# Six transformer layers on one Trainium2 core: every engine's instructions in another order, an item spread over five steps

## The chip, the cores and the metric

The kernel runs on all 8 cores of one Trainium2 chip. Each core takes one sequence of the batch and computes the whole model for it; the cores do not exchange anything in the part that is changed. The metric is the device time of the slowest core in microseconds (us). Of the kernel before there are three timed runs, from 1069.57 to 1070.65 us with a median of 1069.77 us, and one profiled execution of 1072.86 us. The five engines are named as the profile names them: PE (TensorE, with its weight loads as PEld), DVE (VectorE), ACT (ScalarE), POOL (GpSimd) and SP (the queue that issues DMAs).

## The reference

A sequence of 512 tokens of width 128 passes four stages, with a normalisation behind each. The second stage, six layers of local attention and a gated feed-forward part, is the one whose order is changed:

```
def attn_layer(x, Wqkv, qs, ksc, Wo):
    q, k, v = jnp.split(x @ Wqkv, 3, -1)            # 16 heads of 64
    q = l2norm(q) * qs;  k = l2norm(k) * ksc
    q = q * cos * scale + rotate_half(q) * sin * scale
    k = k * cos * inv + rotate_half(k) * sin * inv
    out = local_attention(q, k, v)                  # windows of 32 keys and the 32 before
    return out @ Wo
def ffn_layer(x, g, bln, W1, b1, W2, b2):
    xn = (x - mu) / jnp.sqrt(var + 1e-05) * g + bln
    a, gate = jnp.split(xn @ W1 + b1, 2, -1)
    return a * gelu(gate) @ W2 + b2
for i in range(DEPTH):                              # 6
    x = attn_layer(shift_tokens(x), ...) + x
    x = ffn_layer(shift_tokens(x), ...) + x
```

The first stage is a filter over 40 tokens, the third a gated recurrence over the tokens (two layers, one token after the other), the fourth a mixture of experts. They are not touched, save that the third stage's preparation for its first two units of tokens, called the entry here, is computed inside the block of the layers.

## The kernel before

The 512 tokens are four units of 128, one for each partition. One unit in one layer is an item, so there are 24 items: item i is unit i mod 4 of layer i // 4. All tiles lie in SBUF and PSUM; weights come by DMA a layer ahead.

What an item does, by the names of the functions, is this. DVE's `shift_unit` makes the shifted x in two parts (four instructions, L1011 and L1014). PE's `project_qk` computes q and k in four blocks of 512 columns (j = 0 to 3, L541), and `project_v` v in two. Per block, ACT's `square` and DVE's `squares` and `floors` and POOL's `root` give the heads' norms, while DVE's `rotate` (L1030, L1036) and POOL's `add` (and, for k, `norm`) apply the rotary tables. `turn_qk` (four transpositions of 128x128, L571) and ACT's `copy_qk` bring q and k to the layout of `scores` (four quarters of four heads). DVE's `maximum` and `offset`, ACT's `exponentials`, DVE's `invert` and the two `normalise` of DVE and of POOL (L481) make the softmax. `turn_p` and `copy_p` transpose it, `values` and `copy_o` apply it to v, `output` (L652) multiplies by Wo. Then `attended` adds the residual and shifts it (L1109, L1113). The feed-forward part begins with a chain of small links over all engines: `mean` (PE, L660), `centre` (DVE, L1122), `centred_square` (ACT), `variance` (PE, L667), `epsilon` (DVE), `ln_root` (POOL), `diagonal` (DVE, L1136), `spread` (PE, L674), `scaling` (DVE), `affine` (ACT). It goes on with `gates` (L682), `ups` (L694), `gelu`, `hidden` and `ffn_output` (L704), and DVE's `ended` (L1163) writes x.

An item's unit must be written by `ended` before the same unit's item of the next layer can be shifted, four items later. So four items are in flight. Each engine runs its own list of instructions in order. That list is written out by hand: a loop over steps `s`, in which every function is called once with a lag, and works on item `s - lag`. Instructions of different engines are tied by semaphores alone (`wait_ge`, `then_inc`). What comes first on an engine is therefore decided by the place in this list, and an instruction that waits holds up all behind it on its engine.

Two banks of PSUM take the transpositions in turn. `group` counts which of them a transposition uses, from the table `GROUPS`, which repeats the order of the eight turns in PE's list with their lags:

```
GROUPS = [("t", 1, LAG_S), ("t", 2, LAG_S), ("p", 0, LAG_AV), ("p", 1, LAG_AV),
          ("t", 3, LAG_S), ("p", 2, LAG_AV), ("p", 3, LAG_AV), ("t", 0, 0)]
```

At the last unit of a layer `next_weights` splits the next layer's qkv weights into a high and a low part, six blocks of 512 columns, on ACT (L815) and on DVE (L990), and POOL's `table_of` (L899) multiplies the rotary tables by the layer's scales.

The entry (class `Entry`) handles the units u = 0 and 1 after the last layer. For each it sums (DVE L148), centres (PE L154, ACT L158 and L162) and normalises twice (PE L167 and L184, DVE L172, L180, L189 and L197, POOL L176), then computes a candidate (PE L202) and two tanh (ACT). Behind its step loop POOL prepares the tile `b3` of the experts (L971 to L984). The block then ends on all engines, and the third stage begins (PE L1464).

## Time and profile before

| what | us |
|---|---|
| median of three runs | 1069.77 |
| profiled execution | 1072.86 |
| its span, first to last instruction of the slowest core | 1071.0 |
| PE, DVE, ACT, POOL busy | 919.5, 863.6, 670.6, 434.2 |
| first `ended` (DVE L1163) | 126.2 |
| twenty-first `ended`, the last layer's first unit | 601.24 |
| last `ended` | 672.17 |
| first PE instruction of the third stage | 672.86 |

The execution's time is 1.9 us longer than its span. The spans of the eight cores lie between 1065.7 and 1071.0 us. A step is read here from one `ended` to the next. Busy times in one stretch are read against its length; an engine that is busy for all of it has no idle time, and one that isn't may wait for others. TensorE's granted clock is a share of its full speed: 1.00 is 2.4 GHz and 0.50 is 1.2 GHz.

### The profile page before, as it was taken

The page shows a single profiled execution, that of the slowest core. Times are in us where ns is not written, and L with a number is a line of the kernel's source. Part 1 is how long each engine was busy: PE and PEld are TensorE (multiplying, and loading weights), DVE is VectorE, ACT ScalarE, POOL GpSimd, SP SyncE. Part 2 cuts the span into 40 slices and gives each one's busy share as a digit, 9 for nine tenths or more (in the row PEclk, how much of TensorE's full clock was granted, in tenths as well). Part 3 has the DMA queues.
Part 4 walks back from the last instruction along what each step waited for, and adds up shares of the span by engine and source line. Part 5 has one row for each costly group of instructions (what it writes and reads, how often), then busy time and mean ns, then how long its engine had stood idle before and what let it go on. Part 6 is the DMA issues. An engine that isn't in the chain of part 4 may idle for free. (4 is left out here: it accounts for less than half of the span.)

```text
span 1071.0 us, 37844 instructions; the slowest of 8 cores (1065.7 to 1071.0 us)
## 1 busy us (share of the span) xinstructions
PE 919.5 (86%) x14714; PEld 735.7 (69%) x14714; DVE 863.6 (81%) x3554; ACT 670.6 (63%) x2474; POOL 434.2 (41%) x366
## 2 busy tenths in 40 slices
PE   7388999999999999999999886678878877778686
PEld 3156878878887887888788675566666666666563
DVE  7288888787788878787888722799999999999765
ACT  0136878877888888788888653455455455555433
POOL 0268677766766766677767602100000000000112
PEclk9669999989999999899999979655555555555589
DMA  3202011110201121020102000100000000000000
GB/s 107 70 10 75 21 53 28 60 53 12 76 11 54 23 73 52 12 75 12 53 14 78 11 1 1 29 5 4 3 5 4 4 4 5 4 4 5 3 0 10
DMA packets 16546, 30.10 MB, mean 28 GB/s; under 512 B 4056, under 2 KB 7408, under 8 KB 16368
## 3 DMA queue, kind: packets, MB, share of 16 engines
q1 hardware_dynamic: 16368, 27.68, 9.1%
q8 instruction: 117, 1.92, 0.7%
q14 instruction: 61, 0.50, 0.2%
HBM read 21.12 MB, written 0.26 MB: 20 GB/s over the span
## 5 line engine op out<-in xcount | busy, mean ns | idle before, releaser
L1754 DVE TENSOR_SCALAR sb_rec_scaled_w<-sb_keep_lru_w,sb_rec_state 128x128 f32<-128x128 f32 x1024 | 246.5, 281 | 1.6
L796 ACT ACTIVATE sb_lay_prob<-ps_lay_bankS,sb_lay_nmax,sb_lay_rn 128x128 f32<-128x128 f32 x384 | 171.6, 468 | 2.9 <-DVE sb_lay_nmax L1088 2.4
L541 PE MATMUL ps_lay_bankA<-sb_keep_wqkv,sb_lay_xs 128*128 128x512 f32 x432 | 143.0, 442 | 26.6 <-DVE sb_keep_wqkv L990 14.8
L912 POOL TENSOR_TENSOR sb_lay_rn<-sb_lay_floor,sb_keep_power 128x8 f32<-128x8 f32 x96 | 158.0, 1646 | 6.9 <-DVE sb_lay_floor L1068 4.5
L1800 DVE TENSOR_TENSOR_SCAN sb_rec_state<-sb_rec_factor,sb_rec_state 128x2 f32<-128x2 f32 x1024 | 143.7, 160 | 12.3 <-ACT sb_rec_factor L1660 4.4
L920 POOL TENSOR_TENSOR sb_lay_rot<-sb_lay_rot,sb_lay_rotb 128x512 f32<-128x512 f32 x96 | 123.4, 1286 | 31.7 <-DVE sb_lay_rotb L1036 31.7
L608 PE MATMUL ps_lay_bankS<-sb_lay_kT,sb_lay_qT 64*128 64x128 f32 x768 | 114.8, 291 | 0.0
L608 PEld LDWEIGHTS ps_lay_bankS<-sb_lay_kT,sb_lay_qT 64*128 64x128 f32 x768 | 96.0, 193 | 27.2 <-issue 27.2
L759 ACT ACTIVATE sb_lay_sq<-ps_lay_bankA 128x512 f32<-128x512 f32 x96 | 58.3, 608 | 73.5 <-PE ps_lay_bankA L541 73.5
L481 POOL TENSOR_TENSOR sb_lay_prob<-sb_lay_prob,sb_lay_rsum 128x512 f32<-128x512 f32 x48 | 50.4, 1050 | 132.5 <-DVE sb_lay_rsum L1096 132.5
L541 PEld LDWEIGHTS ps_lay_bankA<-sb_keep_wqkv,sb_lay_xs 128*128 128x128 f32 x432 | 74.5, 200 | 40.3 <-issue 15.1
L1447 PE MATMUL ps_keep_a0even<-sb_rec_factor,sb_rec_scaled_w 128*32 128x1 f32 x2040 | 72.5, 201 | 29.5 <-ACT sb_rec_factor L1660 6.4
L1447 PE MATMUL ps_keep_a0odd<-sb_rec_factor,sb_rec_scaled_w 128*32 128x1 f32 x2048 | 73.0, 202 | 26.1 <-DVE sb_rec_scaled_w L1754 4.8
L1660 ACT ACTIVATE sb_rec_factor<-ps_keep_a0even 128x1 f32<-128x1 f32 x256 | 43.8, 171 | 74.3 <-PE ps_keep_a0even L1447 74.2
L1660 ACT ACTIVATE sb_rec_factor<-ps_keep_a0odd 128x1 f32<-128x1 f32 x256 | 43.8, 171 | 71.3 <-PE ps_keep_a0odd L1447 71.1
L1447 PEld LDWEIGHTS ps_keep_a0even<-sb_rec_factor,sb_rec_scaled_w 128*32 128x32 f32 x2040 | 51.5, 140 | 52.1 <-DVE sb_rec_scaled_w L1754 30.8
L1447 PEld LDWEIGHTS ps_keep_a0odd<-sb_rec_factor,sb_rec_scaled_w 128*32 128x32 f32 x2048 | 52.0, 141 | 48.4 <-DVE sb_rec_scaled_w L1754 33.3
L796 ACT ACTIVATION_READ_ACCUMULATOR sb_lay_prob<-ps_lay_bankS,sb_lay_nmax,sb_lay_rn 128x1 f32 x384 | 82.0, 214 | 0.0
L1077 DVE TENSOR_REDUCE sb_lay_smax<-ps_lay_bankS 128x4 f32<-128x512 f32 x96 | 65.1, 678 | 19.6 <-PE ps_lay_bankS L617 15.7
L1447 PE MATMUL ps_rec_a1odd<-sb_rec_factor,sb_rec_scaled_w 128*32 128x1 f32 x2048 | 72.3, 200 | 4.7 <-ACT sb_rec_factor L1660 4.4
L1447 PE MATMUL ps_rec_a1even<-sb_rec_factor,sb_rec_scaled_w 128*32 128x1 f32 x2040 | 72.1, 201 | 0.9 <-ACT sb_rec_factor L1660 0.5
L1730 POOL TENSOR_TENSOR sb_rec_base<-sb_keep_x,sb_keep_xn 128x256 f32<-128x256 f32 x2 | 1.7, 837 | 175.1 <-DVE sb_rec_state L1800 175.1
(348 smaller groups left out, 2231.7 us busy)
## 6 DMA issues: line engine op xcount, KB each, us to landing
sb_keep_wraw<-att_wqkv SPq DMA_DIRECT2D x36, 256.0 KB, 6.7
...
```

Source lines behind the costliest of these rows:

```text
L481: eng.tensor_tensor(prob[:, heads, :], prob[:, heads, :], rsum[:, heads].unsqueeze(2).broadcast_to([P, HQ, P]), ALU.mult).then_inc(done, 1)
L541: last = pe.matmul(bank[:, :], xs[a][:, i % 2, :], wqkv[c][:, j, :], start=(n == 0), stop=(n == 2))
L608: last = pe.matmul(bank[:, k * P:(k + 1) * P], qT[rows, pair, :], kT[rows, pair, i % 2, :], start=False, stop=k == HQ - 1 and u == 0, skip ...
L759: act.activation(sq[:, j % 2, :], bankA[j % 2][:, :], ACT.Square).then_inc(sq_done, 1)
L796: last = act.activation(prob[:, place, :], bankS[q % 2][:, k * P:(k + 1) * P], ACT.Exp, bias=nmax[:, place:place + 1], scale=rn[:, i % 2, ...
L912: pool.tensor_tensor(rn[:, i % 2, j, :], floor[:, i % 2, j, :], keep["power"][:, 0:1].broadcast_to([P, HB]), ALU.pow).then_inc(rn_done, 1)
L920: pool.tensor_tensor(rot[:, i % 2, j, :], rot[:, i % 2, j, :], rotb[:, j % 2, :], ALU.add).then_inc(added, 1)
L1077: dve.tensor_reduce(smax[:, heads], bankS[q % 2][:, :].rearrange("p (h e) -> p h e", e=P), AX.X, ALU.max, negate=True).then_inc(smax_done, 1)
L1447: last = pe.matmul(out[m:m + COLS, :], weights[:, m:m + COLS], src, start=start, stop=stop, skip_group_check=True)
L1660: act.activation(factor[n][:, 1, t:t + 1], column(n, t), ACT.Sigmoid, scale=-1.0).then_inc(kept_scaled[n], 1)
L1754: dve.tensor_scalar(scaled_w[n][:, t % 2, :], w[:, W_HF[n], :], v[n][:, t:t + 1], None, ALU.mult).then_inc(kept_scaled[n], 1)
L1800: dve.tensor_tensor_scan(state[n][:, BEFORE:TO, t + 1], factor[n][:, :, t], state[n][:, V:TO + 1, t], 0.0, ALU.mult, ALU.add).then_inc(v_d ...
```

## The change

The calls in the step loops of PE, ACT, POOL and DVE stand in another order and with other lags; the functions called are the same, and so are tiles, banks and the arithmetic. The lags are counted anew for each engine (PE from 4 to 8, ACT from 3 to 7, POOL from 4 to 7, DVE from 0 to 4), so that an item takes part in five consecutive steps of an engine's list, where there were four. `next_weights` and `table_of` follow with their own lags. The entry's calls are spread over the steps by lags of 6 to 11. `GROUPS` has the new order, `copies` counts the transpositions' copies, and `two_before` says what a transposition has to wait for in its bank. `act_tanh` waits for the tanh of the unit before.

```
-    LAG_S, LAG_AV, LAG_WO = 1, 2, 3
+    LAST_LAG = 11
...
-            u = s - (ITEMS - UNITS + LAG_WO + 1)
+            u = s - lag - (ITEMS - UNITS)
...
-            return range(ITEMS + LAG_WO + 1)
+            return range(ITEMS + LAST_LAG)
...
-        GROUPS = [("t", 1, LAG_S), ("t", 2, LAG_S), ("p", 0, LAG_AV), ("p", 1, LAG_AV),
+        GROUPS = [("t", 3, 6), ("p", 2, 7), ("p", 3, 7), ("t", 0, 5),
+                  ("t", 1, 5), ("t", 2, 5), ("p", 0, 6), ("p", 1, 6)]
...
+        def copies(name, j, i):
+            at, s = place(name, j, i)
+            before = sum(min(max(s - lag, 0), ITEMS) for a, _, lag in GROUPS if a != "u")
+            return before + sum(item(s, lag) is not None for a, _, lag in GROUPS[:at] if a != "u")
...
-                need(pe, t_out, n - 1)
+                if two_before(name, j, i):
+                    pe.wait_ge(*two_before(name, j, i))
...
     def act_tanh(self, act, u):
         act.wait_ge(self.cand_in, u + 1)
+        need(act, self.tn_done, u)
```

DVE around `ended` and `shift_unit`, in an ordinary step, before (`sb_keep_x` is the layers' x, `sb_lay_xs` what `shift_unit` writes, `rsum` is of `invert`, `smax` and `nmax` are of `maximum` and `offset`, `vtok` is of `copy_v`):

```order
L1163 SCALAR_TENSOR_TENSOR sb_keep_x<-ps_lay_bankW,sb_lay_vec,sb_lay_xa 128x128
L1030 TENSOR_TENSOR sb_lay_rot<-ps_lay_bankA,sb_lay_tab 128x512
L1036 TENSOR_TENSOR sb_lay_rotb<-ps_lay_bankA,sb_lay_tab 128x8x32 x2
L1096 RECIPROCAL sb_lay_rsum<-sb_lay_psum 128x4
L1077 TENSOR_REDUCE sb_lay_smax<-ps_lay_bankS 128x4
L1061 TENSOR_REDUCE sb_lay_ss<-sb_lay_sq 128x8
L1096 RECIPROCAL sb_lay_rsum<-sb_lay_psum 128x4
L1088 TENSOR_TENSOR sb_lay_nmax<-sb_lay_smax,sb_lay_rn 128x4
L1011 CAST sb_lay_xs<-sb_keep_x 64x128 x2
L1014 TENSOR_TENSOR sb_lay_xs<-sb_keep_x,sb_lay_xs 64x128 x2
L1052 COPY sb_lay_vtok<-ps_lay_bankA 128x512 x2
```

and the same place now (L1194 is `ended`, L501 `normalise`, L1099 `floors`, L1042 and L1045 `shift_unit`):

```order
L1083 COPY sb_lay_vtok<-ps_lay_bankA 128x512
L1194 SCALAR_TENSOR_TENSOR sb_keep_x<-ps_lay_bankW,sb_lay_vec,sb_lay_xa 128x128
L501 TENSOR_TENSOR sb_lay_prob<-sb_lay_prob,sb_lay_rsum 128x512
L1099 TENSOR_SCALAR sb_lay_floor<-sb_lay_ss 128x8
L1042 CAST sb_lay_xs<-sb_keep_x 64x128 x2
L1045 TENSOR_TENSOR sb_lay_xs<-sb_keep_x,sb_lay_xs 64x128 x2
L1108 TENSOR_REDUCE sb_lay_smax<-ps_lay_bankS 128x4
```

Between `ended` and `shift_unit` stood a rotation, two `invert`, a `maximum`, a `squares` and an `offset`; now there are one `normalise` and one `floors`. On PE `ffn_output` was followed by `project_v`, `values`, `project_v`, `scores`, `output` and `project_qk` j = 0; now it is followed by `values`, `project_v`, two `turn_qk` and `project_qk` j = 0.

DVE around `epsilon` (L1129, now L1160) and `diagonal` (L1136, now L1167), in an ordinary step, before:

```order
L1030 TENSOR_TENSOR sb_lay_rot<-ps_lay_bankA,sb_lay_tab 128x512
L1036 TENSOR_TENSOR sb_lay_rotb<-ps_lay_bankA,sb_lay_tab 128x8x32 x2
L1129 TENSOR_SCALAR sb_lay_var<-ps_lay_bankW 128x1
L1136 TENSOR_SCALAR sb_lay_diag<-sb_keep_ident,sb_lay_rstd 128x128
L1061 TENSOR_REDUCE sb_lay_ss<-sb_lay_sq 128x8
```

and now:

```order
L1108 TENSOR_REDUCE sb_lay_smax<-ps_lay_bankS 128x4
L1160 TENSOR_SCALAR sb_lay_var<-ps_lay_bankW 128x1
L1119 TENSOR_TENSOR sb_lay_nmax<-sb_lay_smax,sb_lay_rn 128x4
L1127 RECIPROCAL sb_lay_rsum<-sb_lay_psum 128x4
L1167 TENSOR_SCALAR sb_lay_diag<-sb_keep_ident,sb_lay_rstd 128x128
L1092 TENSOR_REDUCE sb_lay_ss<-sb_lay_sq 128x8 x2
L1175 TENSOR_TENSOR sb_lay_z<-sb_lay_yc,ps_lay_bankW 128x128
```

`epsilon` and `diagonal` stood next to each other and now have an `offset` and an `invert` between them. On POOL `ln_root` stood between a `normalise` and a `root`, and now it stands between an `add` and a `normalise`. On PE `variance` and `spread` had a `turn_qk`, `values` and a `turn_p` between them, and now a `turn_qk`, `project_qk` j = 3 and `values`.

DVE at the entry of unit 0 (L172, L180, L189, L197 are of the entry, with `sb_lay_in_` in the names), before:

```order
L172 TENSOR_SCALAR sb_lay_in_var<-ps_lay_bankA 128x1
L1109 TENSOR_TENSOR sb_lay_xa<-sb_keep_x,ps_lay_bankW 128x128
L1113 COPY sb_lay_xs<-sb_lay_xa 64x128 x2
L481 TENSOR_TENSOR sb_lay_prob<-sb_lay_prob,sb_lay_rsum 128x512 x2
L990 TENSOR_TENSOR sb_keep_wqkv<-sb_keep_wraw,sb_keep_wqkv 128x512 x2
L180 TENSOR_SCALAR sb_lay_in_diag<-sb_keep_ident,sb_lay_in_rstd 128x128
L1122 TENSOR_TENSOR sb_lay_yc<-sb_lay_xs,ps_lay_bankW 128x128
L1077 TENSOR_REDUCE sb_lay_smax<-ps_lay_bankS 128x4
L189 TENSOR_TENSOR sb_keep_x<-sb_lay_in_yc,ps_lay_bankA 128x128
L1096 RECIPROCAL sb_lay_rsum<-sb_lay_psum 128x4
L1088 TENSOR_TENSOR sb_lay_nmax<-sb_lay_smax,sb_lay_rn 128x4
```

and now, from the last item's `scaling` on:

```order
L1175 TENSOR_TENSOR sb_lay_z<-sb_lay_yc,ps_lay_bankW 128x128
L1185 SCALAR_TENSOR_TENSOR sb_lay_h<-ps_lay_bankO,sb_lay_vec,sb_lay_gl 128x128 x3
L1194 SCALAR_TENSOR_TENSOR sb_keep_x<-ps_lay_bankW,sb_lay_vec,sb_lay_xa 128x128
L172 TENSOR_SCALAR sb_lay_in_var<-ps_lay_bankA 128x1
L180 TENSOR_SCALAR sb_lay_in_diag<-sb_keep_ident,sb_lay_in_rstd 128x128
L189 TENSOR_TENSOR sb_keep_x<-sb_lay_in_yc,ps_lay_bankA 128x128
L172 TENSOR_SCALAR sb_lay_in_var<-ps_lay_bankA 128x1
L180 TENSOR_SCALAR sb_lay_in_diag<-sb_keep_ident,sb_lay_in_rstd 128x128
L197 SCALAR_TENSOR_TENSOR sb_keep_xn<-sb_keep_x,sb_keep_gain,ps_lay_bankA 128x128
```

The entry's links stood among the instructions of the layers' items. On DVE all of them but the sums now come behind the last `ended` (L1194), those of unit 1 behind those of unit 0. On POOL the four roots of the entry (L176) stood between the items' instructions, and now they stand in a row behind the last `ln_root`, directly ahead of the preparation of `b3`.

## Rows read from the trace of the kernel before

**Rows 1.** Windows: stretch, its us; busy PE, PEld, DVE, ACT, POOL; clock, DMA, GB/s.

```profile
294.69:317.76 23.07, 23.07 (x227) 19.31 (x227) 18.90 (x54) 19.63 (x56) 16.21 (x14) 1.00 0.05 12
317.76:343.45 25.69, 23.78 (x227) 19.24 (x226) 23.00 (x56) 20.77 (x58) 18.53 (x15) 1.00 0.19 55
219.39:249.69 30.30, 28.39 (x227) 22.97 (x226) 23.56 (x56) 20.95 (x58) 19.06 (x15) 0.83 0.16 47
601.24:636.41 35.17, 27.49 (x224) 22.37 (x224) 14.58 (x41) 18.88 (x57) 9.53 (x10) 0.76 0.04 9
636.41:658.56 22.15, 15.39 (x150) 13.36 (x150) 8.14 (x28) 12.53 (x41) 3.61 (x5) 0.92 0.00 1
658.56:672.17 13.61, 8.56 (x72) 7.36 (x72) 2.97 (x11) 2.28 (x6) 5.41 (x15) 0.87 0.00 1
```

**Rows 2.** Timeline of PE, boundary step: start, us, what [idle before <-releaser].

```profile
326.92 0.49 PE L660 MATMUL ps_lay_bankW<-sb_lay_xs,sb_keep_mean 128*128 128x128 f32 x2 [0.84 <-DVE sb_lay_xs L1113]
...
331.56 0.96 PE L541 MATMUL ps_lay_bankA<-sb_keep_wqkv,sb_lay_xs 128*128 128x512 f32 x3 [0.83 <-DVE sb_lay_rotb L1036]
```

**Rows 3.** Timeline of DVE, the same boundary step.

```profile
324.18 2.69 DVE L1113 COPY sb_lay_xs<-sb_lay_xa 64x128 f32<-64x128 f32 x2
...
328.10 2.13 DVE L990 TENSOR_TENSOR sb_keep_wqkv<-sb_keep_wraw,sb_keep_wqkv 128x512 fp32r<-128x512 f32 x2
```

**Rows 4.** Timeline of POOL, the same boundary step.

```profile
324.40 2.37 POOL L899 TENSOR_TENSOR sb_lay_tab<-sb_keep_table,sb_lay_scale 128x1024 f32<-128x1024 f32 x1
```

**Rows 5.** Timeline of DVE, an ordinary step.

```profile
274.31 0.47 DVE L1011 CAST sb_lay_xs<-sb_keep_x 64x128 fp32r<-64x128 f32 x2
274.81 0.60 DVE L1014 TENSOR_TENSOR sb_lay_xs<-sb_keep_x,sb_lay_xs 64x128 fp32r<-64x128 f32 x2
...
277.89 1.10 DVE L1113 COPY sb_lay_xs<-sb_lay_xa 64x128 f32<-64x128 f32 x2
...
279.02 1.29 DVE L481 TENSOR_TENSOR sb_lay_prob<-sb_lay_prob,sb_lay_rsum 128x512 f32<-128x512 f32 x2
...
286.77 0.29 DVE L1136 TENSOR_SCALAR sb_lay_diag<-sb_keep_ident,sb_lay_rstd 128x128 f32<-128x128 f32 x1 [0.67 <-POOL sb_lay_rstd L939]
...
294.11 0.35 DVE L1163 SCALAR_TENSOR_TENSOR sb_keep_x<-ps_lay_bankW,sb_lay_vec,sb_lay_xa 128x128 f32<-128x128 f32 x1 [1.40 <-PE ps_lay_bankW L704]
```

**Rows 6.** Timeline of PE, an ordinary step.

```profile
277.85 0.60 PE L571 MATMUL ps_keep_a0odd<-sb_keep_ident,sb_lay_rot 128*128 128x128 f32 x4
278.28 0.60 PE L571 MATMUL ps_keep_a0even<-sb_keep_ident,sb_lay_rot 128*128 128x128 f32 x4
...
293.14 0.94 PE L704 MATMUL ps_lay_bankW<-sb_lay_h,sb_lay_w 128*128 128x128 f32 x6
293.83 0.94 PE L541 MATMUL ps_lay_bankA<-sb_keep_wqkv,sb_lay_xs 128*128 128x512 f32 x3
294.69 0.39 PE L638 MATMUL ps_lay_bankO<-sb_lay_pT,sb_lay_vtok 128*64 128x96 f32 x4
...
295.96 0.96 PE L541 MATMUL ps_lay_bankA<-sb_keep_wqkv,sb_lay_xs 128*128 128x512 f32 x3
```

**Rows 7.** Timeline of PE, the last item's lone normalisation.

```profile
663.58 0.49 PE L660 MATMUL ps_lay_bankW<-sb_lay_xs,sb_keep_mean 128*128 128x128 f32 x2 [0.89 <-DVE sb_lay_xs L1113]
...
664.79 0.38 PE L667 MATMUL ps_lay_bankW<-sb_keep_mean,sb_lay_ysq 128*128 128x1 f32 x2 [0.72 <-ACT sb_lay_ysq L829]
...
666.37 0.49 PE L674 MATMUL ps_lay_bankW<-sb_lay_diag,sb_keep_ones 128*128 128x128 f32 x2 [1.20 <-DVE sb_lay_diag L1136]
...
667.76 1.65 PE L682 MATMUL ps_lay_bankW<-sb_lay_xn,sb_lay_w 128*128 128x128 f32 x6 [0.91 <-ACT sb_lay_xn L840]
```

**Rows 8.** Timeline of POOL, the end of the layers.

```profile
665.95 0.29 POOL L971 CAST sb_keep_b3part<-sb_keep_b 128x128 bf16<-128x128 f32 x1
...
668.38 2.90 POOL L984 TENSOR_TENSOR sb_keep_b3pick<-sb_keep_b3part,sb_keep_own 128x128 bf16<-128x128 bf16 x8
```

**Rows 9.** The page's costliest groups: busy, mean ns, idle before.

```profile
L481 POOL TENSOR_TENSOR sb_lay_prob<-sb_lay_prob,sb_lay_rsum 128x512 f32<-128x512 f32 x48 | 50.4, 1050 | 132.5 <-DVE sb_lay_rsum L1096 132.5
```

More of the change, by code:

```diff
@@ L625, in values @@
                 u = i % UNITS
-                pe.wait_ge(t_out, max(group("p", 2 * half + k, i) for k in range(2)) + 1)
+                pe.wait_ge(t_out, max(copies("p", 2 * half + k, i) for k in range(2)) + 1)
                 pe.wait_ge(vmix_in[i % 2], 32 * (i // 2 + 1))
@@ new lines, in _ @@
+                copy_qk(s, 3, 5)
+                next_weights(s, (2, 3), 4)
+                gelu(s, 0, 7)
+                gelu(s, 1, 7)
+                gelu(s, 2, 7)
+                copy_p(s, 2, 6)
+                copy_p(s, 3, 6)
+                exponentials(s, 1, 5)
+                next_weights(s, (4, 5), 4)
+                copy_qk(s, 0, 4)
+                copy_o(s, 1, 6)
+                u = entering(s, 10)
+                if u is not None:
+                    entry.act_copy(act, u)
@@ new lines, in _ @@
+                square(s, 0, 3)
+                exponentials(s, 2, 5)
+                copy_qk(s, 1, 4)
+                copy_qk(s, 2, 4)
+                next_weights(s, (0, 1), 3)
+                u = entering(s, 10)
+                if u is not None:
+                    entry.act_square_x(act, u)
+                square(s, 1, 3)
+                u = entering(s, 11)
+                if u is not None:
+                    entry.act_tanh_tanh(act, u)
+                copy_p(s, 0, 5)
+                copy_p(s, 1, 5)
@@ L1196, in _ @@
-                offset(s, 3, lag=LAG_S + 1)
+                squares(s, 2, 1)
+                scaling(s, 4)
+                invert(s, 3, 3)
+                rotate(s, 2, 1)
+                u = entering(s, 9)
+                if u is not None:
+                    entry.dve_floor(dve, 2 * u + 1)
+                next_weights(s, (4, 5), 2)
+                floors(s, 1, 1)
+                u = entering(s, 9)
+                if u is not None:
+                    entry.dve_diag(dve, 2 * u + 1)
@@ L1197, in _ @@
+                u = entering(s, 9)
+                if u is not None:
+                    entry.dve_normed(dve, u)
+                rotate(s, 3, 1)
+                maximum(s, 1, 2)
+                hidden(s, 0, 4)
+                invert(s, 0, 2)
+                hidden(s, 1, 4)
+                hidden(s, 2, 4)
+                offset(s, 1, 2)
+                copy_v(s, 0, 1)
+                ended(s, 4)
+                normalise(s, 0, 2)
+                u = entering(s, 8)
                 if u is not None:
@@ L1233, in _ @@
-                floors(s, 2)
-                hidden(s, 2)
-                next_weights(s, (0, 1))
-                ended(s)
-                rotate(s, 3)
+                copy_v(s, 1, 1)
+                squares(s, 3, 1)
+                invert(s, 1, 2)
+                maximum(s, 3, 2)
+                normalise(s, 1, 2)
+                floors(s, 3, 1)
+                squares(s, 0, 0)
+                attended(s, 3)
+                rotate(s, 0, 0)
+                offset(s, 3, 2)
+                centre(s, 3)
```

342 lines of the change are left out of this document (154 added, 188 removed).

## The prediction

> **What bounds the kernel now.** I read the busy table and the 40 slices first: only the first 60% of the span, the layers, is touched, so the rest (one serial chain on VectorE and ScalarE) stays. Then I cut the layers into steps, from one `ended` (the write of an item's x, DVE L1163) to the next. In an ordinary step TensorE is busy 23.07 of 23.07 us at granted clock 1.00, while VectorE has 18.9, ScalarE 19.6 and GpSimd 16.2 [rows 1]: TensorE is the bound and has no idle time to give back. An order cannot shorten these steps by more than what it changes in the spacing of TensorE's own instructions.
>
> The gain has to come from the other steps. The first is the layer boundary, five of them. There VectorE (23.0) and ScalarE (20.8) also split the next layer's weights, and the step takes 25.69 us, 2.62 more than the ordinary one [rows 1]. TensorE's waits say where: 0.84 us before the mean (L660) for VectorE's `xs2` copies, 0.83 us before `project_qk` j=2 (L541) for `rotate` [rows 2]. Behind both stands VectorE: its two copies took 2.69 us instead of 1.10, because GpSimd's table multiplication of 2.37 us ran beside them, and the two weight splits behind them 2.13 [rows 3 to 5]. Two of the five boundaries are dearer: 30.30 us with a mean clock of 0.83, so part of the step ran at the lower level (1.2 instead of 2.4 GHz) after those same waits; that is 4.61 us more than 25.69.
>
> The second is the drain. From the twenty-first `ended` (601.24) to the last, three steps take 35.17, 22.15 and 13.61 us, together 70.93, with TensorE busy only 27.5, 15.4 and 8.6 [rows 1]. Two of them carry the entry of the recurrence (two RMS/LN chains per unit of 128 tokens), each link queued between the layers' instructions on all engines.
>
> **The change part by part.** The multiset of instructions per item stays, so TensorE's 23.07 us stay too.
>
> *Steady steps.* What can differ is the spacing of TensorE's blocks: a transposition group of four is charged 0.43 us behind a projection (277.85 to 278.28) [rows 6], and what stands in front of it changes for several of the eight groups a step. I set up the new sequence with the spacings of like neighbours of before and get 23.16 us, 0.1 more: 0.1 x 23 steps = +2 us. Bounds: one group that costs half of itself more or less, +-0.2 per step, so -2 to +7 us.
>
> The other question is whether TensorE waits in the new order. I walked through one step, putting each wait against its producer. The three tightest:
> (a) `shift_unit` of the next item. It now stands right behind `ended`: `ended` 0.35, one `normalise` 0.65 (half of 1.29), a floor, casts 0.47, subtractions 0.60 = 2.1 us [rows 5]. `ended` starts 0.97 us after the first matmul of `ffn_output` (293.14 to 294.11) [rows 5, 6]. On TensorE `project_qk` j=0 comes after `ffn_output` and `project_v` (1.55 us together, 293.14 to 294.69), `values` (1.27) and two transposition groups (0.86) = 3.7 us [rows 6]. Needed 3.1, there 3.7: margin 0.6.
> (b) The mean behind `attended`. Between `output` and the mean stand three transposition groups and a projection (0.86, 293.83 to 294.69), 3 x 0.43 + 0.86 = 2.15 us [rows 6]; `attended` needs about 0.3 for the sum plus the 1.10 of the copies [rows 5]: margin 0.5 to 0.7.
> (c) `spread` behind `variance`. Of the lone chain this link takes 1.58 us (664.79 to 666.37) [rows 7]; between them now stand a transposition group, a projection and `values`, 0.43 + 0.86 + 1.27 = 2.6, and the variance's own short time: margin 1.0.
> All other waits (scores on the copies and exponentials, turns on GpSimd's adds and norms, the alternation of banks) come out with 1 us or more. So I take no new wait: 0, with 0.5 us a step, the size of the smaller margins, as the far end (+12).
>
> *Boundaries.* ScalarE's and VectorE's splits of the six weight blocks now lie at three places over two steps, and `attended` no longer runs beside the table multiplication: that stands behind the third add, and `attended` meets a root of 128x8 elements at most. VectorE's split of blocks 0 and 1 comes just before `diagonal`, which can push `spread` by up to 2.13 - 1.0 = 1.1 us. I take the 2.62 gone: 5 x 2.62 = -13; with 1.1 left each time, -8. The two stretches at the lower clock followed waits of TensorE; without these I take both gone, 2 x 4.61 = -9; far ends: 0, or -9.
>
> *Drain.* VectorE now does each link of the entry behind the last `ended`, as the order shows; the three steps are free of it. The last interval was a lone chain and stays at 13.6. For the first I take the ordinary 23.07 less the five projections that no longer come (5 x 0.86) = 19; for the second 15, near the last and far below 22.15, because its TensorE work (15.39 with the entry's in it) fills it. Sum 47.6, and 3 more for a lower clock at the end: 50.6 instead of 70.9, -20.
>
> The entry then stands alone, in series: unit 0 from `dve_floor` on, then all of unit 1, since its deviation needs unit 0's candidate read. By the lone chain's links [rows 7] (matmul to the next matmul over centre and square 1.21, over floor, root and diagonal 1.58, over scaling and ScalarE 1.39): 1.2 + 1.39 + 1.58 + about 1.8 (to unit 1's deviation, an estimate: such a link and a tanh) + 1.21 + 1.58 + 1.39 + 1.2 (to the last root) = 11.3 us. And a thing that is easy to miss: GpSimd's preparation of `b3` (665.95 to 671.28, 5.33 us [rows 8]) ran beside the last item; now it is queued behind the fourth entry root, so it lies after everything, and the stage ends with its slowest engine. 11.3 + 5.3 + 0.7 at a lower clock = 17.3, where 0.7 us lay before: +16.6. The drain nets -20 + 17 = -3 (bounds: -10 if the middle steps shrink to TensorE's own busy time, +8 if the second stays at 22 us).
>
> *Fill.* The first item's chain is as long as before, and TensorE's queue begins alike: 0, +-4.
>
> Sum: +2 - 13 - 9 - 3 = -23 against the profiled execution of 1072.86 us (span 1071.0, 1.9 around it), so 1049.9. The runs' median is 1069.77, 3.1 below that execution; I carry the difference over: **1046.5 us**.
>
> **A rule against it.** GpSimd and VectorE collide: beside a 128x1024 GpSimd instruction the two copies took 2.69 us [rows 3, 4]. In the new order `diagonal` is issued when GpSimd has just gone from `ln_root` to a `normalise` of 1.05 us [rows 9]; before it takes 0.29 with nothing of that size beside it [rows 5]. If it is held for that instruction, link (c) takes 1.58 + 1.05 = 2.6 of the 2.6 and a little that it has.
> The Trainium skill (SBUF — State Buffer, "Who interferes with whom") says that copies, casts and tensor_scalar instructions of VectorE can take a port pair shared with GpSimd, and that whoever comes second is blocked for the whole instruction; by that rule `diagonal` is held each time, and the trace agrees for the copies.
>
> **The rivals.**
> 1. *Collision in every step* (the `diagonal` case above): next to nothing is left, and whatever else is late then shows as a wait. With 0.3 us a step, 23 x 0.3 = 7: 1053. For: the copies' 2.69. Against: 2.6 still fits.
> 2. *Slower: `shift_unit` late in every step.* Place: `project_qk` j=0 behind `ended`, `normalise`, casts, on a loop that every item goes round. Where a 128x512 GpSimd instruction holds the casts, the 0.6 margin becomes a wait of about 0.5 us (1.05 - 0.6), 23 x 0.5 = 12; and as two of five stalled steps lost 4.61 us to the clock, 9 of 23 would cost 42 more: 1046.5 + 54 = 1100. Without the clock's part it decides from 1 us per step (23 of gain / 23 steps), with it from 0.2. Against: at that place GpSimd is waiting for a floor that stands behind `ended`.
> 3. *The drain loses*: entry and `b3` cost their 17, and the middle steps stay bound by ScalarE's exponentials, net +8 rather than -3: 1058.
> 4. *The boundaries stay*: the splits are as much work as before, VectorE's 23.0 us fill the step wherever they lie; only steady steps and drain are left, +2 - 3, so 1069: no change.
>
> **How the numbers follow.** Forecast 0.50, rival 1 0.14, rival 2 0.12, rival 3 0.16, rival 4 0.08. A difference under 0.2% (2.1 us) is about what the measurement cannot tell from none. Faster: forecast, rivals 1 and 3, and 0.03 of rival 4, whose sum lies a hair under the old time, = 0.83; same: the rest of rival 4 = 0.05; slower: rival 2 = 0.12. Low end: steady -2 instead of +2, drain -10 instead of -3, fill -4: 1031.5. High end: boundaries -8 instead of -13, drain +8 instead of -3: 1062.5. Range 1031 to 1063, which leaves out rival 2 and most of rival 4.
>
> **What would show it.** Right: TensorE busy throughout ordinary steps near 23.2 us; no wait over 0.3 us at the mean and at `project_qk` j=2 in a boundary step; clock 1.00 from the fill to the drain; the last `ended` some 20 us earlier relative to the twenty-first; then 16 to 19 us in which only entry links and GpSimd's `b3` run. Wrong: a TensorE wait that comes back in every step (behind `shift_unit`, `attended` or `diagonal`), a lower clock inside the layers, or a second drain step still above 20 us.

## The result, and the profile after

The changed kernel takes 1040.58 us (median of 4 runs, 1040.06 to 1044.01) where the kernel before, in 4 runs beside it, takes 1070.0 (1069.57 to 1070.65): ratio 0.9731, 95% interval 0.971 to 0.9753. The profiled execution took 1040.90 us, its span is 1038.9. The prediction was 1046.5 with a range of 1031 to 1063: faster, and in the range, 5.9 us too high. Here and below, runs over 1.5% above the fastest of their kernel, in which some cores had a lower granted clock than the rest, are left out of the medians and ratios.

Cut at the same events, the two spans compare so:

| stretch | before, us | after, us | difference | predicted |
|---|---|---|---|---|
| start to the first projection | 54.85 | 52.47 | -2.4 | 0 |
| first projection to the first `ended` (fill) | 71.38 | 66.16 | -5.2 | 0 +-4 |
| first to twenty-first `ended` | 475.01 | 452.06 | -22.95 | +2 -13 -9 = -20 |
| last three intervals of `ended` | 70.93 | 50.27 | -20.7 | -20 |
| last `ended` to the third stage | 0.68 | 18.68 | +18.0 | +17 |
| third stage | 398.1 | 399.3 | +1.1 | 0 |

The spans differ by 32.1 us and the medians by 29.4, as the profiled execution of the kernel before lies 3 us above its median and that of the changed kernel 0.3.

The windows of the changed kernel between those events (columns: window, its length, each engine's busy us with its instructions, TensorE's granted clock, DMA share, GB/s), answering [rows 1]: first the fill, then all steps together, the four steps that make up one layer, the three of the drain, and the tail behind the last `ended`.

```profile
52.47:118.63 66.16, 58.80 (x446) 45.72 (x453) 61.22 (x147) 43.30 (x123) 53.91 (x41) 0.90 0.15 39
118.63:570.69 452.06, 443.15 (x4287) 378.74 (x4340) 385.28 (x1052) 386.87 (x1091) 336.94 (x265) 1.00 0.16 44
299.49:322.47 22.98, 22.53 (x225) 19.26 (x226) 20.45 (x57) 20.83 (x62) 17.50 (x14) 1.00 0.21 62
322.47:343.96 21.49, 21.04 (x198) 18.10 (x203) 18.02 (x51) 17.65 (x50) 16.10 (x13) 1.00 0.06 14
343.96:366.55 22.59, 22.28 (x217) 18.94 (x221) 18.25 (x51) 19.60 (x60) 16.09 (x13) 1.00 0.28 89
366.55:389.93 23.38, 22.81 (x228) 19.47 (x233) 20.59 (x54) 19.31 (x54) 17.96 (x14) 1.00 0.06 13
570.69:591.36 20.67, 19.54 (x211) 16.82 (x215) 10.96 (x32) 17.28 (x52) 9.56 (x8) 1.00 0.06 13
591.36:606.78 15.42, 13.37 (x139) 11.84 (x142) 7.02 (x22) 11.08 (x34) 2.60 (x3) 0.89 0.01 2
606.78:620.96 14.18, 9.50 (x76) 8.30 (x76) 3.17 (x12) 2.62 (x8) 0.54 (x1) 0.79 0.00 1
620.96:639.64 18.68, 7.31 (x20) 5.05 (x21) 3.32 (x13) 2.16 (x9) 7.06 (x19) 0.50 0.00 0
```

The same cut of the kernel before, for its fill and its steps together:

```profile
54.85:126.23 71.38, 63.77 (x449) 48.83 (x450) 59.78 (x142) 42.95 (x121) 54.91 (x41) 0.84 0.12 36
126.23:601.24 475.01, 465.46 (x4341) 385.13 (x4340) 390.70 (x1051) 389.91 (x1091) 337.15 (x266) 0.98 0.15 42
```

Read the clock column first: 0.98 over all steps before (two dips), 1.00 after. Then the lengths: a layer's four steps now take 22.98, 21.49, 22.59 and 23.38 us and come back to within some 0.1 us of that in all five rounds of four; the step that was 25.69, or 30.30 with the lower clock, is gone from the list. The three steps that were undisturbed before (21.49, 22.9 and 23.07, together 67.46) are 21.5, 22.59 and 23.37 now, together 67.46 again.

TensorE's waits between the first and the twenty-first `ended` (columns: who waited for whom, us in total, times, longest), where two of 0.8 us stood at each boundary [rows 2]:

```profile
PE ps_lay_bankS L628 <- issue: 3.1, 19, 0.2
PE ps_lay_bankS L628 <- ACT sb_lay_qT L799: 0.2, 1, 0.2
```

This list holds waits above 0.15 us. The 19 of the first line are no waits: 55 of the 80 matmuls in front of that place (the mask of the scores, L625) are missing from the record, which is also why TensorE's busy sum of 443.15 falls short of 452.06. So another engine makes TensorE wait once, for 0.2 us, in 452 us, and five times for 0.12, as experiment 11 shows. Next, rows of the timeline (start, length, engine and line, what it does, and in brackets its idle time before): `attended`'s copies and what stands beside them and beside the table of the same boundary, then one `diagonal`, then the tail.

```profile
374.42 0.47 DVE L1144 COPY sb_lay_xs<-sb_lay_xa 64x128 f32<-64x128 f32 x2
...
387.04 2.34 POOL L929 TENSOR_TENSOR sb_lay_tab<-sb_keep_table,sb_lay_scale 128x1024 f32<-128x1024 f32 x1
...
387.94 1.46 DVE L1119 TENSOR_TENSOR sb_lay_nmax<-sb_lay_smax,sb_lay_rn 128x4 f32<-128x4 f32 x1
389.32 0.68 DVE L1083 COPY sb_lay_vtok<-ps_lay_bankA 128x512 f32<-128x512 f32 x1
389.93 0.34 DVE L1194 SCALAR_TENSOR_TENSOR sb_keep_x<-ps_lay_bankW,sb_lay_vec,sb_lay_xa 128x128 f32<-128x128 f32 x1
...
403.18 1.04 POOL L501 TENSOR_TENSOR sb_lay_prob<-sb_lay_prob,sb_lay_rsum 128x512 f32<-128x512 f32 x1
...
403.25 1.05 DVE L1167 TENSOR_SCALAR sb_lay_diag<-sb_keep_ident,sb_lay_rstd 128x128 f32<-128x128 f32 x1 [0.49 <-POOL sb_lay_rstd L969]
...
620.96 0.35 DVE L1194 SCALAR_TENSOR_TENSOR sb_keep_x<-ps_lay_bankW,sb_lay_vec,sb_lay_xa 128x128 f32<-128x128 f32 x1 [1.29 <-PE ps_lay_bankW L724]
...
633.46 0.54 POOL L176 TENSOR_TENSOR sb_lay_in_rstd<-sb_lay_in_var,sb_keep_power 128x1 f32<-128x1 f32 x1 [2.76 <-DVE sb_lay_in_var L172]
633.96 0.29 POOL L1002 CAST sb_keep_b3part<-sb_keep_b 128x128 bf16<-128x128 f32 x1
...
636.39 2.90 POOL L1015 TENSOR_TENSOR sb_keep_b3pick<-sb_keep_b3part,sb_keep_own 128x128 bf16<-128x128 bf16 x8
636.76 0.31 ACT L211 ACTIVATE sb_keep_tn<-sb_lay_in_ni 128x128 f32<-128x128 f32 x1
...
639.64 0.77 PE L1500 MATMUL ps_keep_a0even<-sb_keep_ones,sb_keep_bias 128*128 128x128 f32 x2 [3.23 <-PEq L369]
```

The two copies take 0.47 us in a boundary where they took 2.69 [rows 3]. The table multiplication takes its 2.34 us as before [rows 4], but now VectorE's small `offset` (L1119) is what waits beside it, 1.46 us instead of 0.16. That uses up what VectorE had to spare there: `ended` starts 1.08 us after the first matmul of `ffn_output` where it takes 0.97 in the other steps, 0.11 late, and TensorE's `project_qk` does not wait for it. `diagonal` does take 1.05 us beside a `normalise` instead of 0.29 [rows 5]. And at the end the order is as foreseen: the fourth entry root, then `b3`, the last tanh finished (637.07) while `b3` still runs, the third stage behind `b3` at 639.64.

### The profile page after: what moved, and what is told of

It reads as the page before. It is cut to its first block and busy times, and to the rows that moved or that the text cites. A ratio compares the mean times of both kernels' runs of the same rounds, so it can differ in the third digit from the quotient of the medians.

```text
span 1038.9 us, 37781 instructions; the slowest of 8 cores (1034.8 to 1038.9 us)
## 1 busy us (share of the span) xinstructions
PE 890.1 (86%) x14648; PEld 726.0 (70%) x14714; DVE 858.3 (83%) x3554; ACT 668.2 (64%) x2474; POOL 434.1 (42%) x366
## 5 line engine op out<-in xcount | busy, mean ns | idle before, releaser
L561 PE MATMUL ps_lay_bankA<-sb_keep_wqkv,sb_lay_xs 128*128 128x512 f32 x432 | 139.7, 434 | 19.5 <-DVE sb_keep_wqkv L1021 14.8
L628 PE MATMUL ps_lay_bankS<-sb_lay_kT,sb_lay_qT 64*128 64x128 f32 x768 | 110.9, 285 | 10.3 <-issue 3.6
L628 PEld LDWEIGHTS ps_lay_bankS<-sb_lay_kT,sb_lay_qT 64*128 64x128 f32 x768 | 92.5, 187 | 26.0 <-issue 26.0
L1696 ACT ACTIVATE sb_rec_factor<-ps_keep_a0odd 128x1 f32<-128x1 f32 x256 | 43.8, 171 | 70.9 <-PE ps_keep_a0odd L1483 70.8
L1067 DVE TENSOR_TENSOR sb_lay_rotb<-ps_lay_bankA,sb_lay_tab 128x256 f32<-128x256 f32 x192 | 71.3, 412 | 0.0
```

Of the source, the lines that this page charges most:

```text
L561: last = pe.matmul(bank[:, :], xs[a][:, i % 2, :], wqkv[c][:, j, :], start=(n == 0), stop=(n == 2))
L628: last = pe.matmul(bank[:, k * P:(k + 1) * P], qT[rows, pair, :], kT[rows, pair, i % 2, :], start=False, stop=k == HQ - 1 and u == 0, skip ...
L1067: last = dve.tensor_tensor(rotb[:, j % 2, :].rearrange("p (h e) -> p h e", e=DH)[:, :, a:a + H2], part[:, :, c:c + H2], sin, ALU.mult)
L1696: act.activation(factor[n][:, 1, t:t + 1], column(n, t), ACT.Sigmoid, scale=-1.0).then_inc(kept_scaled[n], 1)
```

## The experiments

**1. The entry moved, nothing else.** In the kernel before (with it goes `act_tanh`'s wait of the change, not shown here):

```diff
-            u = s - (ITEMS - UNITS + LAG_WO + 1)
+            u = s - (ITEMS + LAG_WO + 1)
...
-            return range(ITEMS + LAG_WO + 1)
+            return range(ITEMS + LAG_WO + 4)
```

> The kernel before, with the recurrence's entry (units 0 and 1) moved behind the last item's steps on every engine, and nothing else moved; the boundaries keep their order. Theory (the drain is a trade of its own): the three intervals between the last four writes of x fall from 35.2, 22.2 and 13.6 to about 21, 15 and 14 us, and 17 to 19 us of lone entry links and b3 lie behind the last of them; net -3, so 1067 us. The boundary intervals stay at 25.7 us, with the two longer ones at the lower clock. Rival (drain loses): the middle intervals stay above 22 us without the entry, net +8: 1078. Rival (most of the 29 us won came from the drain): net -15 or more, 1055.

Measured 1070.86 us, ratio 1.0008 (0.999 to 1.0025): no difference. Its windows from the twenty-first `ended` to the third stage:

```profile
599.14:620.53 21.39, 20.66 (x212) 16.73 (x212) 12.52 (x34) 18.16 (x53) 8.02 (x8) 1.00 0.06 13
620.53:636.08 15.55, 12.37 (x140) 10.47 (x142) 6.05 (x22) 11.16 (x36) 2.60 (x3) 1.00 0.01 2
636.08:649.56 13.48, 8.45 (x72) 7.25 (x72) 2.97 (x11) 2.29 (x6) 0.55 (x1) 0.87 0.00 1
649.56:669.96 20.40, 8.14 (x25) 5.63 (x25) 3.80 (x15) 2.73 (x11) 7.11 (x19) 0.55 0.00 0
```

The three steps fall to 50.4 us, as in the changed kernel, and 20.4 come back as a tail: -0.8 in the trace. In the old order the drain is a trade that pays for itself and no more; in the changed kernel it comes to -20.7 +18.0, so that nearly all of the 29 us came from elsewhere.

**2 to 4. What the boundary is made of.** From the kernel before, without the five later table multiplications (every layer reads layer 0's table), without the splits of layers 1 to 5 (every layer reads layer 0's weights), and without both (the waits and indices that follow from it are not shown):

```diff
-                if s % UNITS == UNITS - 1 and s + 1 < ITEMS:
-                    table_of(s // UNITS + 1)
```

```diff
                     for j in blocks:
-                        if s - lag < ITEMS - 1 or j < NQK:
+                        if s - lag == ITEMS - 1 and j < NQK:
```

> The kernel before without GpSimd's five later rotary-table multiplications (2.37 us each): every layer turns with layer 0's table, so what is left out is the per-layer scale of queries and keys. Theory (two causes at the boundary, the table's hold on the xs2 copies and the weight splits): the copies take 1.1 us or less instead of 2.69, the wait of 0.84 us before the mean goes, the one before project_qk j=2 stays; 0.8 to 1.3 us less at each of five boundaries, 4 to 6 us, and 9 more if the two stretches at the lower clock go: 1055 to 1066. Rival (the table alone): both waits go, 13 + 9 = 22 us, 1048. Rival (the splits alone): the copies are faster, the interval stays 25.7, 1070.

> The kernel before without the splits of the weights of layers 1 to 5 on ScalarE and VectorE (every layer projects with layer 0's weights; the weights are still loaded, and the last split, for the third stage, stays). Theory (two causes): the wait of 0.83 us before project_qk j=2 goes, the 0.84 us before the mean stays, since the table multiplication still holds the copies; 1.3 to 1.8 us less at each boundary, 6 to 9 us, and 9 more if the lower clock goes: 1052 to 1064. Rival (the splits alone): all of 13 + 9, 1048. Rival (the table alone): 1070.

> The kernel before without the five later table multiplications and without the splits of layers 1 to 5 (every layer computes with layer 0's table and projection weights). Alone, the first took 2.08 us of each boundary step (25.69 to 23.61) and the second 0.90 (to 24.80); together 2.98, more than the 2.62 by which the boundary exceeds an ordinary step. Theory (the two stand in one queue on VectorE and part of each hides behind the other): the boundary step falls to 22.9 to 23.1, the level of the ordinary step, no lower; 20 intervals take 452 to 453 us, as in the changed kernel (452.06), so the new order had nothing left to win there. Rival (they add up): 22.7, and the changed kernel's boundary of 22.97 still holds 0.25 us of the two.

Measured: 1053.13 us (0.9829, 0.9801 to 0.9857) without the tables; without the splits 1059.92 in the profiled execution and 1059.51 in one other, too few for a ratio; 1052.29 (0.9822, 0.9808 to 0.9836) without both. A boundary step of each, in that order, one row from each kernel's windows:

```profile
215.29:238.91 23.62, 22.68 (x224) 19.31 (x226) 20.94 (x55) 20.77 (x58) 16.46 (x14) 1.00 0.20 61
```

```profile
217.63:242.43 24.80, 23.26 (x224) 19.24 (x226) 19.80 (x52) 19.00 (x54) 18.52 (x15) 1.00 0.19 57
```

```profile
216.25:239.32 23.07, 23.07 (x227) 19.31 (x226) 17.69 (x52) 18.88 (x54) 16.21 (x14) 1.00 0.20 62
```

From 25.69 the step falls by 2.07 without the tables, by 0.89 without the splits, and to 23.07 without both: the two overlap (2.96 apart, 2.62 together), and the floor is TensorE's 23.07. Which of them is the larger I had the other way round: the table's hold on VectorE is most of the boundary. In all three the clock is 1.00 in all steps from the first to the twenty-first `ended`; without the tables the wait before the mean is gone and the one before `project_qk` is 0.48 us, without the splits the second is gone and the first is 0.85, and either was enough to lose both dips, on all eight cores. The two waits together do not bring a dip each time: of the eight cores of the kernel before six have two dips and two have one, and in experiment 1 three have none. The steps from the first to the twenty-first `ended` take 455.4, 461.3 and 452.6 us, and 452.06 in the changed kernel: the new order, with all the work in place, is at the level that the old one reaches with tables and splits left out.

**5. `b3` out of the tail.** The changed kernel, with GpSimd's `b3` lines (L1000 to L1015) issued in the step loop behind the last item's `normalise` (`if s == ITEMS + 5:`), where GpSimd waits 10.2 us for the last `ln_root`.

> The changed kernel with GpSimd's preparation of b3 (14 instructions, 5.33 us) issued behind the last item's second normalise, where GpSimd waits 10.2 us for the last ln_root, and not behind the fourth entry root. Theory (the tail ends with b3): ScalarE's last tanh of the entry then ends the stage, at 637.1 instead of b3's 639.3; 2.2 to 2.7 us less, 1038.1 us. Rival (something else holds the start of the third stage): 1040.6, no change, and a wait of the same length at its first instruction.

Measured 1038.63 us (0.9692, 0.967 to 0.9714), 2.0 less than the changed kernel; in the traces the tail is 16.41 us instead of 18.68. `b3` lay behind the last root as the prediction said, but only 2.3 of its 5.3 us are to be won by moving it: the entry's own last links, from that root to the last tanh, lie beside it for 3.1 us.

**6. The entry beside the last two items.** The changed kernel with each link of the entry next to a like link of the layers, unit 0 along item 22, unit 1 along item 23 (40 calls on four engines, two of them shown), `b3` early as in experiment 5, and the candidate in a bank of the scores, so that unit 1's deviation does not wait for unit 0's tanh:

```diff
                 mean(s, 7)
+                if s == ITEMS + 5:
+                    entry.pe_variance(pe, 0)
...
                 spread(s, 8)
...
+                if s == ITEMS + 7:
+                    entry.pe_variance(pe, 3)
...
-        entry = Entry(f, keep, quarter(bankA[0], 0), quarter(bankA[1], 0), quarter(bankA[0], 1))
+        entry = Entry(f, keep, quarter(bankA[0], 0), quarter(bankA[1], 0), quarter(bankS[0], 0))
```

> The changed kernel with the entry's links placed beside like links of the last two items (unit 0 beside item 22's mean, variance and spread, unit 1 beside item 23's), b3 in GpSimd's gap before the last ln_root, and the candidate in a bank of the scores, so that unit 1's deviation no longer waits for unit 0's tanh. Theory (the last two items' steps are chains of latencies with idle engines, so that the entry hides in them): the last three intervals grow by 0.3 to 1 us in all, the tail behind the last write of x falls from 18.7 to 1 to 3 us; 15 us less, 1024 to 1028 us. Rival (links queue behind each other as in the kernel before): intervals of 22 us or more again, 1040 or above.

Measured 1024.29 us (0.9567, 0.9552 to 0.9583): 16 us under the changed kernel, some 2 of which are those of experiment 5; the best of all. Its drain in windows:

```profile
571.55:592.22 20.67, 19.83 (x213) 16.83 (x215) 11.16 (x33) 17.27 (x52) 9.55 (x8) 1.00 0.06 13
592.22:606.72 14.50, 13.01 (x147) 11.36 (x147) 8.63 (x27) 11.64 (x37) 5.39 (x10) 1.00 0.01 2
606.72:621.16 14.44, 11.52 (x88) 10.46 (x88) 4.64 (x19) 3.52 (x11) 4.83 (x12) 0.76 0.00 1
621.16:622.31 1.15, 0.18 (x2) 0.03 (x1) 0.35 (x1) 0.62 (x3) 0.04 (x1) 1.00 0.00 0
```

The steps are no longer than without the entry (49.6 us against 50.3), and 1.15 us of tail is left. So neither of the two orders had to pay for the entry: before, the three steps that carried it took 70.9 us; after, it stood alone for 18.7.

**7 to 10. The margin in front of `project_qk`.** The changed kernel with `shift_unit` later in VectorE's list. Of the first and the second:

```diff
                 floors(s, 2, 1)
-                if s - 0:
-                    shift_unit(s, 0)
                 next_weights(s, (2, 3), 1)
                 maximum(s, 2, 2)
                 offset(s, 2, 2)
+                if s - 0:
+                    shift_unit(s, 0)
                 copy_v(s, 1, 1)
                 squares(s, 3, 1)
```

(the second has the two lines behind `squares(s, 3, 1)`). The third and fourth have `shift_unit` behind `offset` and behind `copy_v(s, 1, 1)`, and `next_weights` moved along behind it.

> The changed kernel with VectorE's shift_unit for the next item behind the third maximum and its offset (0.85 us later). Theory (margin of 0.7 us before project_qk j=0, then a wait): TensorE waits 0.1 to 0.3 us there in each of 23 steps, 2 to 7 us, 1043 to 1048 us; waits this short leave the clock at 1.00. Rival (waits in many steps bring the lower clock, 4.61 us in two of five): up to 42 us more, 1085. Rival (the margin was larger than it looks): 1040.6.

> The changed kernel with shift_unit later still, behind the third maximum, its offset, the second copy of the values and the fourth sum of squares (2.1 to 2.3 us later). Theory: less the margin of 0.7 us, a wait of 1.4 to 1.6 us in each of 23 steps, 32 to 37 us, 1073 to 1078 us if the clock stays at 1.00. Rival (the clock falls after waits of this size, as in the kernel before after 0.8): 4.6 us more in two of five steps or in more, 1115 and above. Rival (other work moves up into the gap): under 1060.

> The changed kernel with shift_unit behind the third maximum and its offset as in after_shift_1, but with the split of weight blocks 2 and 3 behind shift_unit again, so that a boundary step delays it no more than any other. In after_shift_1 the five boundary steps grew by 6.3 to 7.8 us, behind a wait of 2.9, the others by 0.1 to 0.2. Theory (the loss of 40 us lay in the five boundary waits alone, made of the two splits of 0.68 and of subtractions of 1.0 and 1.2 us instead of 0.28 beside GpSimd's norm and add): every step grows by 0.1 to 0.3, the clock stays at 1.00 in the layers, 1043 to 1047 us. Rival (the later place costs it, the splits do not matter): 1075 or more.

> The changed kernel with shift_unit behind the third maximum, its offset and the second copy of the values (1.55 us later), the split of blocks 2 and 3 behind it. Theory (what decides is which GpSimd instruction runs beside it): the subtractions then begin beside GpSimd's norm and add and take about 0.9 and 1.2 us instead of 0.28 each, so that TensorE waits 2.2 to 2.6 us in every step and the clock falls in every step as in after_shift_2: 5 to 6 us a step, 1155 to 1180 us. Rival (only the place in VectorE's queue counts): 1.55 less the margin of 0.7, 0.85 us a step, about 20 us: 1060, or 1060 to 1100 with the lower clock in some steps.

| `shift_unit` behind | us | steps, first to twenty-first `ended` | TensorE's wait in front of `project_qk` j=0 |
|---|---|---|---|
| `floors` (the changed kernel) | 1040.58 | 452.06 | none |
| `offset`, splits behind (1b) | 1046.38 | 456.03 | none over 0.15 |
| `offset`, splits ahead (1) | 1080.99 | 490.66 | 2.92 at the boundary, else none |
| `copy_v`, splits behind (1c) | 1187.58 | 590.25 | 2.65 to 2.78 in every step |
| `squares` (2) | 1202.98 | 596.88 | 2.91 to 3.42 in every step |

My expectations for the first and the second were far off (1043 to 1048 and 1073 to 1078 us, their rivals with the lower clock 1085 and above 1115), and 1c went 8 us past its range. For the first, I had not seen that the splits would then stand ahead of `shift_unit` in a boundary, nor what it would then run beside. Timeline rows of that kernel at one boundary:

```profile
318.42 1.28 DVE L1021 TENSOR_TENSOR sb_keep_wqkv<-sb_keep_wraw,sb_keep_wqkv 128x512 fp32r<-128x512 f32 x2
...
320.42 0.50 DVE L1042 CAST sb_lay_xs<-sb_keep_x 64x128 fp32r<-64x128 f32 x2
320.96 2.28 DVE L1045 TENSOR_TENSOR sb_lay_xs<-sb_keep_x,sb_lay_xs 64x128 fp32r<-64x128 f32 x2
...
320.73 1.09 POOL L959 TENSOR_TENSOR sb_lay_rot<-sb_lay_rot,sb_lay_rn 128x512 f32<-128x512 f32 x1
321.79 1.30 POOL L950 TENSOR_TENSOR sb_lay_rot<-sb_lay_rot,sb_lay_rotb 128x512 f32<-128x512 f32 x1
```

The two subtractions take 2.28 us instead of 0.57, each until the GpSimd instruction beside it ends. With the splits put behind again (1b) nothing is held, every step grows by 0.13 to 0.28 us and the clock stays: the place alone, 0.85 us later, uses the margin up and costs 4 us over 20 steps (1.5 more lie in a drain whose second step ran at a clock of 0.79). In 1c, 0.7 us further on, the second cast and the first subtraction meet GpSimd's `norm` and `add` in every step:

```profile
399.69 1.25 DVE L1042 CAST sb_lay_xs<-sb_keep_x 64x128 fp32r<-64x128 f32 x2
400.98 1.57 DVE L1045 TENSOR_TENSOR sb_lay_xs<-sb_keep_x,sb_lay_xs 64x128 fp32r<-64x128 f32 x2
...
399.81 1.04 POOL L959 TENSOR_TENSOR sb_lay_rot<-sb_lay_rot,sb_lay_rn 128x512 f32<-128x512 f32 x1
400.81 1.26 POOL L950 TENSOR_TENSOR sb_lay_rot<-sb_lay_rot,sb_lay_rotb 128x512 f32<-128x512 f32 x1
```

```profile
366.39:396.93 30.54, 27.09 (x225) 23.05 (x226) 22.49 (x57) 20.92 (x62) 17.20 (x14) 0.83 0.15 47
396.93:425.99 29.06, 25.71 (x198) 21.93 (x203) 19.94 (x52) 17.76 (x50) 16.13 (x13) 0.82 0.05 11
```

2.82 us instead of 1.01 for the four; of the wait of 2.67, 1.81 is this hold, and the 0.86 left is what the place alone gives (1.55 later, less a margin of 0.7). The windows show the rest: the clock is 0.82 and 0.83 in these two steps, 0.82 to 0.94 in all, and 0.85 over the twenty. A step costs 6.9 us more (138.2 over 20), of which the wait is 2.7, and the 4.2 left are put down to the lower clock; a mean clock of 0.85 over a step of 29.5 us stands for a loss of 4.4. The five boundaries of kernel 1 cost 7.2 each, 2.9 of wait and 4.3 of clock; kernel 2 costs 7.2 a step, 3.0 and 4.2. In all three, every step with a wait of 2.65 us or more ran in part at the lower level (1.2 instead of 2.4 GHz). That costs more than the wait itself on average; the least is 1.8 us (in 1c, a step of 27.10 at a clock of 0.94).

**11. `diagonal` without its neighbour.** The changed kernel, GpSimd's first root put between `ln_root` and the `normalise`:

```diff
                 ln_root(s, 7)
+                root(s, 0, 4)
                 normalise(s, 2, 6)
...
                 normalise(s, 3, 6)
-                root(s, 0, 4)
                 add(s, 2, 4)
```

> The changed kernel with GpSimd's first root (128x8, 1.64 us) directly behind ln_root, in place of the fourth quarter's place behind both normalises; so diagonal meets a root and not a normalise of 1.04 us. Theory (the wide instruction holds diagonal, a root does not; and the hold was free because spread has the time): diagonal takes 0.29 us instead of 1.05 in all steps, the steps stay at 21.5 to 23.4 us, 1040.6 us. Rival (any GpSimd instruction holds it): diagonal takes 1.5 us or more, spread is late by 0.3 to 0.5 us in each step, 1048 to 1090. Rival (the hold did cost): 1030 to 1036.

Measured 1044.34 us (0.9747, 0.9721 to 0.9772), where I had expected no change. All 24 `diagonal`s of the changed kernel and then of this one (columns: count, ns least/median/most, first and last start):

```profile
L1167 DVE TENSOR_SCALAR sb_lay_diag<-sb_keep_ident,sb_lay_rstd x24: 286/1056/1065, 109.3 to 614.1; 128x128 f32<-128x128 f32 x24
```

```profile
L1167 DVE TENSOR_SCALAR sb_lay_diag<-sb_keep_ident,sb_lay_rstd x24: 278/286/1054, 111.4 to 617.3; 128x128 f32<-128x128 f32 x24
```

Beside the root, 1.64 us long, `diagonal` takes 0.29 in all steps from the first to the twenty-first `ended`. Two of a layer's steps do not get shorter for it, 21.51 and 22.59 against 21.5 and 22.59. The last one does, 23.08 against 23.37: there `diagonal` stands behind two splits as well, and in the changed kernel TensorE idles 0.12 us before `spread` at that place, which is gone here. The boundary step grows from 22.97 to 23.69. There the wide GpSimd instructions, each some 1.6 us later, meet others of VectorE's:

```profile
410.06 2.22 DVE L1021 TENSOR_TENSOR sb_keep_wqkv<-sb_keep_wraw,sb_keep_wqkv 128x512 fp32r<-128x512 f32 x2
412.21 1.25 DVE L1099 TENSOR_SCALAR sb_lay_floor<-sb_lay_ss 128x8 f32<-128x8 f32 x1
```

The pair of splits takes 2.22 us instead of 1.28, a floor 1.25 instead of 0.16, and `hidden` makes TensorE wait 0.49 us before `ffn_output`. So the hold on `diagonal` cost nothing in three of four steps and at most 0.3 us in the fourth, and taking it away has put a dearer one in its place.

## Why the prediction was right, and where it was off

- *The bound.* TensorE sets the steps and no order shortens them: right; the three undisturbed steps of a layer sum to 67.46 us in both orders. The term of +2 for other spacings was too large: 0.0. A slip lies in the last sum: 1049.9 less 3.1 is 1046.8, not 1046.5.
- *Boundaries, -13:* measured 5 x 2.72 = -13.6. The mechanism was right (the copies away from the table, the splits spread). Its division was not worked out there; experiments 2 to 4 show 2.07 for the table, 0.89 for the splits, sharing 0.34.
- *Lower clock, -9:* measured -9.2 in the two profiles. The reading that the dips follow the boundary's waits is borne out by experiments 2 to 4 (fewer waits, no dips) and 7 to 10 (waits put back, dips back, 4.2 to 4.3 us each; forecast 4.61). That it was two dips is in part the luck of the execution: other cores and executions of the old order had none, one or two.
- *Drain, -20 +17:* measured -20.7 +18.0. Intervals 20.67, 15.42 and 14.18 for 19, 15 and 13.6. In the tail the entry's links up to the end of the last root took 13.0 us (620.96 to 634.0) for 11.3, and `b3` with the start of the third stage 5.6 for 5.3, where 0.7 had been set for a lower clock. Of the 1.7, 0.7 is one link, the one estimated at 1.8 (from unit 0's second `pe_spread` to unit 1's deviation, 625.67 to 628.17, 2.50); the other seven are 1.0 longer together, at a granted clock of 0.50, where a pair of 128x128 matmuls takes 0.80 us for the 0.49 of [rows 7]. Alone, in the old order, the same trade won 0.8 in the trace and nothing that the runs can tell (experiment 1).
- *Fill, 0 +-4:* missed, -5.2. The step that failed is "TensorE's queue begins alike" at a chain "as long as before": the two orders wait at different places, and the clock follows. In the old order TensorE waits for `copy_v` (L1052) some 30 us after the first projection, and on the slowest core the clock is at 0.50 for 3.25 us behind that wait; in the new order it keeps 1.00. The wait and the window behind it, then the same part of the changed kernel's fill to its end:

```profile
PE ps_lay_bankA L541 <- DVE sb_lay_vtok L1052: 2.7, 1, 2.7
```

```profile
87.60:90.85 3.25, 3.25 (x12) 2.85 (x13) 3.22 (x7) 1.20 (x2) 1.99 (x2) 0.50 0.37 81
```

```profile
85.00:118.60 33.60, 32.78 (x332) 27.58 (x336) 30.13 (x74) 27.64 (x81) 27.87 (x22) 1.00 0.22 60
```

All eight cores of the kernel before have that wait (2.71 us on six, 1.3 and 1.4 on the two whose clock is low already from 27.5 us on) and a stretch at the lower level there, and their fills take 69.4 to 71.8 us. In the changed kernel no core waits over 1.1 us from 15 us on, none of its eight cores has such a stretch, and their fills take 65.9 to 66.2, although their mean clocks lie anywhere from 0.89 to 0.94. In experiment 5, same order, seven cores take 65.9 to 66.2 as well, and the one whose clock falls again late takes 69.57. An estimate from these rows: 2.7 of wait and half of 3.25 at half speed are 4.3 of the 5.2. The clock also first rises earlier in the new order (after 8 to 14 us, against 13 to 19); why, and how the difference divides between order and clock, stays open.
- *The 5.9 us between forecast and result.* Of the traces' 9.0 (1049.9 against 1040.90) the fill is 5.2, the steps 3.0, the start 2.4 and the drain's intervals 0.7, while the tail and the third stage took 1.0 and 1.1 more. Some 3 of the 9.0 are no part of the 5.9, as the forecast carried over the 3.1 between profile and median and the changed kernel has but 0.3. The start and the third stage are chance: over the cores the first projection lies at 50.2 to 54.9 us before and 49.7 to 54.2 after, and the third stage takes 398.1 to 399.4 and 397.5 to 399.3.
- *Margins.* (a) `shift_unit`, predicted 0.6: 0.85 us later costs 0.13 to 0.28, so the margin is 0.6 to 0.7. (b) the mean, predicted 0.5 to 0.7: 1.0 in the boundary looked at above (copies done 374.89, mean 375.89). (c) `spread`, predicted 1.0: `diagonal` is held as in the argument against the change, and TensorE does not wait, but for 0.12 us in the one step of four where two splits stand ahead of `diagonal`.
- *Rivals.* Rival 1's collision happened in 23 of 24 items and cost at most 0.3 us in one step of four, where 7 us were set for 0.3 in each (experiment 11). Rival 2 did not happen, and its price was real: its trigger is a wide GpSimd instruction beside `shift_unit`, and 2.1 us of delay in one step of four (0.85 and the splits' 1.28) or 1.55 in all bring it about. What kept it off is what the prediction put against it: when `shift_unit` runs, GpSimd is in a root (389.35 to 390.98 in the boundary shown above), and the next root has waited for the floor behind `ended`. Rival 3 fell with the drain, rival 4 with the boundary.

The Trainium skill (SBUF — State Buffer, "Who interferes with whom") says that VectorE's casts, copies and tensor_scalars can need the port pair shared with GpSimd, that an instruction with two inputs in SBUF contends with a GpSimd instruction that reads SBUF, and that whoever comes second is blocked for the whole instruction. The runs agree for GpSimd's 128x512 and 128x1024 instructions: `diagonal` 1.05, `offset` 1.46, a subtraction of `shift_unit` 1.25 us. They do not for its root: a power over 128x8 elements lasts 1.64 us, and beside it casts take their 0.22, subtractions 0.28 and `diagonal` 0.29. Here the measurement decides.
